# Attention and FFN layer on 8 cores: output weights, dummy matmuls and row-maximum pieces placed anew around the first scores

### What is the reference?

```python
c_q, c_kv = h @ W_DQ + b_DQ, h @ W_DKV + b_DKV             # 32 wide
q = concat(c_q @ W_UQ + b_UQ, c_q @ W_QR + b_QR)           # 8 heads of 128 + 32
k = concat(c_kv @ W_UK + b_UK, broadcast(h @ W_KR + b_KR))
attn = softmax(q @ k.T / sqrt(160))
x = layernorm(h + (attn @ (c_kv @ W_UV + b_UV)) @ W_O + b_O)
out = layernorm(x + (silu(x @ wg.T) * (x @ wu.T)) @ wd.T)  # weights int / 127, 384 hidden
```

### What does the change do?

In TensorE's order, the output weights of heads 0 to 3 and two more pieces (8 and 9) now come ahead of the value transposes, behind piece 7; one dummy matmul stands ahead of `rows(0)` and one ahead of the first scores. The query biases move two pieces earlier and write to `misc` instead of `ctx_ps`. All eight pieces of head 1 are issued in the first step: two after the first scores, two after the second scores, and two, the last, between the second output weights and the loop. ScalarE copies the first output weights out ahead of the values; VectorE scales the biases after its fourth maximum instead of its sixth.

```diff
--- before.py
+++ after.py
@@ -56,7 +56,7 @@
     ADDS, SLOTS = 6, 2
 
 
-    WARM_START, WARM_NORM = 11, 8
+    WARM_START, WARM_ROW, WARM_NORM = 11, 1, 8
     assert D == P and TT == 2 and NC == 4
 
 
@@ -64,8 +64,8 @@
 
     HP = NC * TT
     PIECES = HEADS * HP
-    counts = ([6, 4, 2] + [HP // STEPS] * NG)[:NG]
-    PRE = (2, 4)
+    counts = ([8, 2, 2] + [HP // STEPS] * NG)[:NG]
+    PRE = (2, 4, 6, 8)
     pieces_at = [[n for n in range(HP + sum(counts[:g]), HP + sum(counts[:g + 1])) if n < PIECES] for g in range(NG)]
 
     Q_EARLY = 3
@@ -401,6 +401,7 @@
                 nc.scalar.copy(ctx_sb[SUM:CR, hd, :], ctx_ps[SUM:CR, 0:T]).then_inc(sum_out, 1)
 
             shift_row(0)
+            output_weights(0)
             act.wait_ge(val_ps, KT)
             nc.scalar.copy(vals[:, :, :], bank(2).rearrange("p (t c) -> p t c", t=KT)).then_inc(vals_ok, 1)
             for g, (hd, s) in enumerate(STEP):
@@ -417,7 +418,6 @@
                     sums(hd - 1)
                 if g == 1:
                     queries(2)
-                    output_weights(0)
                     output_weights(1)
                 if s == ROW_STEP and hd + 1 < HEADS:
                     shift_row(hd + 1)
@@ -521,9 +521,9 @@
             queries_lo(0)
             for n in range(HP):
                 maximum(n)
-                if n == 5:
+                if n == 3:
                     dve.wait_ge(u_ps, 1)
-                    nc.vector.tensor_scalar(u[:, :, :], ctx_ps[:, T:T + TILES].rearrange("p (t h) -> p h t", h=HEADS),
+                    nc.vector.tensor_scalar(u[:, :, :], misc[:, 0:TILES].rearrange("p (t h) -> p h t", h=HEADS),
                                             2.0, None, ALU.mult).then_inc(u_ok, 1)
             head_maxima(0)
 
@@ -535,7 +535,7 @@
                     for n in pieces_at[0][:PRE[0]]:
                         maximum(n)
                     queries_lo(1)
-                    for n in pieces_at[0][PRE[0]:PRE[1]]:
+                    for n in pieces_at[0][PRE[0]:PRE[2]]:
                         maximum(n)
                     queries_lo(2)
                 if g and queries_in(g - 1) is not None:
@@ -555,7 +555,7 @@
                     dve.wait_ge(wffn_hi_ok, 1)
                     nc.vector.tensor_tensor(wffn_lo[:, :], wffn[:, 0:2 * H], wffn_hi[:, :],
                                             ALU.subtract).then_inc(wffn_lo_ok, 1)
-                pieces = pieces_at[g][PRE[1] if g == 0 else 0:]
+                pieces = pieces_at[g][PRE[2] if g == 0 else 0:]
                 if s == SHIFT_STEP and hd + 1 < HEADS:
 
                     later = [n for n in pieces if n >= (hd + 2) * HP]
@@ -641,7 +641,7 @@
 
             def query_biases():
                 for t in range(TT):
-                    last = nc.tensor.matmul(ctx_ps[:, T + t * HEADS:T + (t + 1) * HEADS], cq[:, t * P:(t + 1) * P],
+                    last = nc.tensor.matmul(misc[:, t * HEADS:(t + 1) * HEADS], cq[:, t * P:(t + 1) * P],
                                             uw[:, :], start=True, stop=True)
                 last.then_inc(u_ps, 1)
 
@@ -778,25 +778,31 @@
             keys(2)
             piece(2)
             piece(3)
+
+            pe.wait_ge(qlo_ok, 1)
+            query_biases()
             keys(3)
             piece(4)
             piece(5)
-            query_biases()
-
-            pe.wait_ge(qlo_ok, 1)
+
+            pe.wait_ge(u_ok, 1)
             queries(1)
             piece(6)
             piece(7)
+            pe.wait_ge(in_vw, 16)
+            output_weights(0, range(HEADS // 2))
+            for n in pieces_at[0][:PRE[0]]:
+                piece(n)
             pe.wait_ge(const, CONST_ALL)
             values(0)
             values(1)
-            for n in pieces_at[0][:PRE[0]]:
-                piece(n)
             pe.wait_ge(ident_ok, 1)
             pe.wait_ge(kf_ok, NC)
+            warm(bank(0), WARM_ROW)
             rows(0)
             values(2)
             values(3)
+            warm(bank(0), WARM_ROW)
 
             pe.wait_ge(filled, 4)
             scores(0)
@@ -805,16 +811,15 @@
 
             pe.wait_ge(vals_ok, 1)
             scores(1)
+            for n in pieces_at[0][PRE[1]:PRE[2]]:
+                piece(n)
 
             pe.wait_ge(qlo_ok, 2)
             queries(2)
-
-            pe.wait_ge(u_ok, 1)
-            pe.wait_ge(in_vw, 16)
-            output_weights(0, range(HEADS // 2))
-
             pe.wait_ge(wvo_ok, 1)
             output_weights(1, range(HEADS // 2))
+            for n in pieces_at[0][PRE[2]:PRE[3]]:
+                piece(n)
 
             for g, (hd, s) in enumerate(STEP):
 
@@ -833,7 +838,7 @@
 
                     pe.wait_ge(parts_in, 4 * 16)
                     queries(queries_in(g))
-                for n in pieces_at[g][PRE[1] if g == 0 else 0:]:
+                for n in pieces_at[g][PRE[3] if g == 0 else 0:]:
                     piece(n)
                 if g == 1:
```

### Where does the old version spend its time?

How to read it: one execution, slowest core, us unless ns; L and a number is a source line. 1 busy time by engine, 2 the same in 40 slices (tenths; PEclk the granted TensorE clock), 3 DMA queues, 4 the chain that set the end, 5 groups by cost and what they waited for, 6 DMA issues and landing times.

```text
span 119.3 us, 2285 instructions; the slowest of 8 cores (115.8 to 119.3 us)
## 1 busy us (share of the span) xinstructions
PE 108.9 (91%) x846; PEld 76.4 (64%) x846; DVE 66.4 (56%) x156; ACT 56.4 (47%) x88; POOL 67.7 (57%) x78
## 2 busy tenths in 40 slices
PE   6999979989799999999999999999999999986830
PEld 2254549858557758678496786877858776732830
DVE  5106883410767894589859849549657102415452
ACT  3145743442316446465445744646545657720400
POOL 2135597069134866964767967696486688402010
PEclk9999985555899999999999999999999999999999
DMA  3999500000000000000000000000000000000001
GB/s 101 201 307 300 193 2 5 28 0 0 0 0 0 0 5 0 0 3 5 3 3 0 5 0 0 0 0 5 0 0 5 0 0 0 5 0 0 0 0 44
DMA packets 2094, 3.65 MB, mean 31 GB/s; under 512 B 257, under 2 KB 1123, under 8 KB 2084
## 3 DMA queue, kind: packets, MB, share of 16 engines
q1 hardware_dynamic: 1896, 3.21, 9.4%
q10 hardware_dynamic: 188, 0.30, 0.8%
HBM read 3.14 MB, written 0.13 MB: 27 GB/s over the span
## 4 chain that ended last, share of the span: by engine, by line
PE 84%; issue 7%; DVE 5%; ACT 1%; POOLq 1%; POOL 1%; DVEq 0%
PE score L695 16%; PE mscore L663 14%; PE ctx_ps L709 14%; PE score L696 14%; PE ctx_ps L704 7%; PE mscore L608 4%; PE ctx_ps L637 3%; DVE mx_part L446 3%; PE misc L757 3%; PE score L616 2%; PE misc L623 2%; PE misc L670 1%; PE misc L763 1%; PE score L630 1%; POOLq L82 1%
## 5 line engine op out<-in xcount | busy, mean ns | idle before, releaser
L446 DVE TENSOR_REDUCE mx_part<-mscore 128x1 f32<-128x512 f32 x64 | 41.1, 684 | 23.6 <-PE mscore L663 23.4
L322 POOL TENSOR_TENSOR p_half<-p_f 128x512 f32<-128x512 f32 x31 | 40.9, 1319 | 21.0 <-ACT p_f L413 16.7
L413 ACT ACTIVATE p_f<-score 128x1024 f32<-128x1024 f32 x32 | 32.8, 1026 | 19.6 <-PE score L696 19.6
L695 PE MATMUL score<-q_hl,k_hi 128*128 128x256 f32 x128 | 35.9, 309 | 0.0
L696 PE MATMUL score<-q_hm,k_lo 65*128 65x256 f32 x128 | 34.0, 294 | 0.0
L695 PEld LDWEIGHTS score<-q_hl,k_hi 128*128 128x128 f32 x128 | 25.8, 202 | 3.8 <-issue 2.5
L696 PEld LDWEIGHTS score<-q_hm,k_lo 65*128 65x128 f32 x128 | 25.9, 202 | 0.5
L663 PE MATMUL mscore<-k_hi,q_hh 128*128 128x512 f32 x64 | 24.2, 442 | 1.1 <-DVE mx_part L446 0.6
L704 PE MATMUL ctx_ps<-p_f,vals 128*32 128x256 f32 x256 | 24.1, 384 | 0.0
L709 PE MATMUL ctx_ps<-p_half,ones 128*1 128x256 f32 x68 | 17.3, 378 | 0.0
L663 PEld LDWEIGHTS mscore<-k_hi,q_hh 128*128 128x128 f32 x64 | 11.2, 199 | 6.0 <-issue 5.3
(11 more groups left out here) (105 smaller groups left out, 110.1 us busy)
## 6 DMA issues: line engine op xcount, KB each, us to landing
xT_sb<-in_xT SPq DMA_DIRECT2D x4, 256.0 KB, 6.3
vw_sb<-in_vw SPq DMA_DIRECT2D x1, 900.0 KB, 8.8
wint<-in_ffw SPq DMA_DIRECT2D x1, 576.0 KB, 11.1
qw_sb<-in_qw ACTq DMA_DIRECT2D x1, 264.0 KB, 3.3
resid<-in_x SPq DMA_DIRECT2D x1, 128.0 KB, 9.1
out<-resid SPq DMA_DIRECT2D x2, 64.0 KB, 1.6
wq_parts<-wq_lo SPq DMA_DIRECT2D x1, 82.5 KB
latw_sb<-in_latw SPq DMA_DIRECT2D x1, 81.5 KB, 3.1
```

The source lines that it names most:

```text
L322: nc.gpsimd.tensor_tensor(p_half[g % 4][:, :], p_f[g % NP][:, 0:2 * T], p_f[g % NP][:, 2 * T:4 * T], ALU.add).then_inc(half_ok, 1)
L413: nc.scalar.activation(p_f[g % NP][:, :], score[g % 2][:, :], ACT.Exp, scale=SCALE).then_inc(pf_ok, 1)
L446: nc.vector.reduce_max(mx_part[:, hd * TT + t, c:c + 1], bank(4 + n % 2), AX.X).then_inc(piece_max, 1)
L695: nc.tensor.matmul(o, k_hi2[:, kt], q_hl[:, head_cols(hd)], start=True, stop=False)
```

### What were the times without the change?

| | |
|---|---|
| time, median of 3 runs | 121.32 us (120.91 to 121.43) |
| the profiled execution's own time | 121.23 us |
| its span, slowest core (core 5) | 119.3 us |
| spans of the 8 cores | 115.8 to 119.3 us |
| mean granted clock, core 0 / core 5 | 0.961 / 0.943 |
| busy: TensorE, VectorE, ScalarE, GpSimd | 91%, 56%, 47%, 57% |
| share of the chain that ended last: TensorE | 84% |

### Faster or slower?

Run time went down by 4.8%.

The changed kernel takes 115.37 us (median of 4 runs, 114.89 to 115.76) where the kernel before took 121.19 us beside it: a ratio of 0.952, 95% interval 0.9475 to 0.956. In some executions of any of these kernels the cores of one die run at a lower granted clock and the time is some per cent longer; medians here are over all executions, ratios and their intervals over the others. The cores' spans are now 111.4 to 113.0 us, where they were 115.8 to 119.3.

What follows compares the result with a forecast made beforehand. TensorE at half clock was taken to set the pace; waits and dummies nearly cancel, so the clock decides: 115.3 us if held, 117.8 us with one short low stretch. Predicted between, nearer the first: 116.4 us, range 114.6 to 119.2.

Steps and rivals of the forecast that it cites:

- the filled wait: Ahead of the transposes: first output weights and pieces 8 and 9 laid into the 0.46 us wait for k_f.
- Size of the clock's part: Core 5, about 17 to 31 us: a clock held throughout returns about half of 13.7 us, some 6 us.
- The worth of a short low stretch: Front, core 0 against core 5: a short low stretch instead of a long one is worth 3.5 us of span.
- These nearly cancel: Front: removed waits of 0.46 and 0.68 us against up to 1 us of dummies, so the clock decides.
- Some tenths: Near the end of the kernel: a second low clock stretch may cost some tenths of a us.
- the gain carries to the end: Later heads: either gain lasts, since TensorE has 84% of the chain that ended last and their order stays.
- a clock held throughout: Front, core 5: the clock never falls, some 6 us is regained and the time is 115.3 us.
- the case of a short low stretch at the front: Front: one short low stretch stays, as on core 0, giving 121.3 - 3.5 = 117.8 us.

### Why was the prediction right, and which terms of it were off?

The forecast was 116.4 us, range 114.6 to 119.2; measured 115.37 us, 4.8% less than before (interval 4.4 to 5.3%).

**The main cause is TensorE's clock.** Before, the granted clock fell to 0.50, the 1.2 GHz level, at 17.2 us on the slowest core and came back at 30.8 us; with the change it is 1.00, 2.4 GHz, on all cores from there to the last head. Moving no work, but putting four dummy matmuls (of ones, whose result nobody reads) into the wait for k_f, the keys that the transposes read, and two behind it, held the clock on all cores and took the kernel from 121.59 to 117.61 us. The kernel before with only two dummies, behind that wait, shows the clock by itself: in one execution, with the same instructions and the same waits, a core where the clock held took 22.44 us from the query latent (the first matmul on the inputs) to the shift row of head 1, and a core where it fell 25.34 us. The Trainium skill (TensorE: Matmul & The Clock Gate, Part 1) states that the array's clock is gated to half unless recent activity releases it. The two levels in these traces, 0.50 and 1.00, agree with that.

**Of the change, the output weights in front of the transposes are what the clock needs.** The prediction named both the filled wait and the dummies without parting them. Without the dummies the changed kernel took 115.31 us and the clock still held on all cores, so they are not needed; with the output weights put back behind the third queries, dummies and pieces kept, it took 119.12 us and the clock fell on six cores. Part of that time is the order: on the two cores where the clock held, the stretch from the query latent to head 1's shift row took 22.62 and 22.64 us, against 20.83 to 20.88 us with the change. Why the output weights hold the clock stays open. They add 1.04 us of work ahead of the transposes, and without them TensorE also waits 0.28 us there; no run parts the two, nor has one the output weights in front without the two pieces (8 and 9) beside them.

**Size of the clock's part: right.** The prediction took 6 us for 13.7 us at half clock. Measured from the query latent to head 1's shift row, the front stretch: 28.12 us before on core 5, and 22.44 us in the order of before with the clock held and two dummies. The dummies cost 0.35 us in the changed kernel (20.86 against 20.51 us without them), and no more in the order of before, where one of them fills a wait of 0.23 us for the shift. So the clock's part is 28.12 - 22.44 = 5.7 us, if the dummies cost nothing there, to 28.12 + 0.35 - 22.44 = 6.0 us, of 7.3 us gained in the front stretch in all (20.84 us on the slowest core after). Some of that is a wait that the low clock itself had lengthened, 0.64 instead of 0.36 us for VectorE's row maxima.

**The worth of a short low stretch was misread.** The prediction took the 3.5 us between the spans of core 5 and core 0 before for what a short low stretch (3.4 us, core 0) instead of a long one is worth. In the front stretch the two differ by 28.12 - 23.89 = 4.2 us; core 0 also began 0.9 us earlier, and lost 1.6 us to a second low stretch at the end, which core 5 did not have.

**"These nearly cancel" was wrong.** The prediction set the waits, 0.46 us for k_f and 0.68 us for wvo (the output weights that ScalarE copies out), against up to 1 us of dummies. The pair of dummies costs 0.35 us at most. The waits removed are more: with the clock held, the order of before also stands 0.36 us for VectorE's row maxima, and the new order is 20.86 instead of 22.44 us, 1.58 us less with the dummies on both sides. The net is 1.2 to 1.6 us gained. The 0.64 us for the maxima and the 0.23 us for the shift stood in the timeline of before, and the prediction left them out of the sum.

**"Some tenths" for a low stretch near the end was too little.** That was the prediction's allowance for a second low stretch. From the transposes behind the last head to the last product the slowest core takes 5.86 us where core 5 before took 4.36: a clock of 0.50 to 0.54 from 103 to 106 us, and FFN matmuls that take 0.41 instead of the 0.28 us that they take once it is back. That is 1.5 us back. It is not new: before, it fell on cores 0, 2, 4 and 6 (5.94 us on core 0), which had time to spare; now that no core is late by the front, a core with the low end is the slowest.

**That the gain carries to the end, as the later heads keep their order: right.** From head 1's shift row to the transpose behind the last head both kernels take 74.90 us.

So the 115.3 us that the prediction gave for a clock held throughout was met partly by luck: 1.2 to 1.6 us more from the order and 1.5 us less at the end nearly cancel. The forecast itself, 116.4 us, lay 1.0 us too high, since it mixed in the case of a short low stretch at the front, which did not occur in the profiled execution.

### What carries over to other kernels?

Read the granted clock per stretch and per core before reading waits: here about 1.5 us of waits and a clock lost for 13.7 us stood in the same place, and the clock was worth about four times as much. Work that must be done anyway, moved ahead of a thin stretch (transposes, one-row matmuls, a short wait), held the clock here as well as dummies did, and costs nothing; six dummies gave 4.0 us, the whole change, whose moved work also took waits away, 5.8. After such a gain look at which core is now the slowest, since a loss that had slack before comes onto the path.

### What did the runs show of the hardware that was not expected?

- The same instructions, in one execution, hold the clock on four cores and lose it on four (the kernel before with two dummies behind the wait for k_f). The Trainium skill (TensorE: Matmul & The Clock Gate, Part 1) says that the window of the clock's activity monitor runs free and does not start anew with a kernel. Cores that differ only in their place in that window would fit this, but no run here shifts that place alone.
- A short wait goes with the fall at the front but does not decide it. Every core that lost the clock there had stood 0.28 to 0.47 us in one wait between 14 and 17 us (for k_f, or for the maxima with the output weights put back), and the cores of the changed kernel, with or without its dummies, and of the kernel with six dummies did not stand there at all. But six cores with the same wait held: four with the two dummies, two with the output weights put back. And with six dummies and the old order TensorE stood 0.7 us for wvo at 23 us, and the clock held. The falls come within the transposes and the shift row or shortly behind them; no run takes those out.
- A lost clock came back after very different times: 3.4 us on core 0 before, 13.7 us on core 5 before, 6.8 us on core 1 with the two dummies, though TensorE was busy in nearly every microsecond of each.
- Whether the clock at the end can be held by more dummies ahead of the FFN was not tried, nor each of the removed waits alone.
